# Fetching rows back inside the second attention, one closing pass, and a store for each tile

## The edit

`across_pass` fetches the rows of steps 0 to 6 (28 of every 32) back into `Y` while step 7 is still computed, stores step 7 on two queues and then fetches its rows; only the rows that the 6 tiles need are stored. A new `closing_pass` takes the place of `reorder_pass`, the second `relu_pass` and `add_norm_pass`: norm, feed-forward, norm, sum with `X`, and the next norm, with all gains on VectorE and three chunks of two tiles. Its TensorE program is that of `relu_pass`. In `rotary_stage` each of the last 5 tiles is added to `X` behind its own last sum and stored by a transfer of its own.

```diff
+def closing_pass(nc, tag, E, X, w, const, n_chunks, ch):
...
+        @block.scalar
+        def _(act):
+
+            def root(i, c):
+                act.wait_ge(momented[i], upto(c))
+                nc.scalar.activation(sd[:, i, c, :], mv[:, i, c, :, 1], ACT.Sqrt, bias=const["eps"][:, 0:1]).then_inc(rooted[i], 1)
+
+            for c in range(n_chunks):
+                root(0, c)
+
+            def step(c, p):
+                if has(c - 1, n_chunks):
+
+                    act.wait_ge(y_ps, upto(c - 2))
+                    for j in range(NJ):
+                        act.wait_ge(h_ps, upto(c - 1, NJ, j - NJ + 1))
+                        nc.scalar.activation(hT[:, j, :], ph[:, j, 0:ch * P], ACT.Relu, bias=w["b1"][:, j:j + 1]).then_inc(h_sb, 1)
+                if has(c - 2, n_chunks):
+                    root(1, c - 2)
+                if has(c - 3, n_chunks):
+                    root(2, c - 3)
+                if has(c, n_chunks):
+
+                    act.wait_ge(x_ps, upto(c))
+                    act.wait_ge(h_ps, upto(c - 2, NJ))
+                    nc.scalar.copy(x1T[:, p, :], pa[:, 0:ch * P]).then_inc(x_T, 1)
+
+            lagged(n_chunks, 2, 3, step)
+
+        @block.vector
+        def _(dve):
+
+            def chunk(c):
+                return slice(c * ch, (c + 1) * ch)
+
+            def norm_moments(i, c, x):
+                for t in range(ch):
+                    nc.vector.bn_stats(st[:, i, t, :], x[:, t, :])
+                dve.drain()
+                for t in range(ch):
+                    last = nc.vector.bn_aggr(mv[:, i, c, t, :], st[:, i, t, :])
+                last.then_inc(momented[i], 1)
+
+            def inverse(i, c):
+                dve.wait_ge(rooted[i], upto(c))
+                nc.vector.reciprocal(rs[:, i, c, :], sd[:, i, c, :])
+                dve.drain()
+
+            def norm_gain(i, c, mid, src, gain, out, add):
+
+                inverse(i, c)
+                for t in range(ch):
+                    nc.vector.scalar_tensor_tensor(out=mid[:, t, :], in0=src[:, t, :], scalar=mv[:, i, c, t, 0:1],
+                                                   in1=gain, op0=ALU.subtract, op1=ALU.mult)
+                dve.drain()
+                for t in range(ch):
+                    last = nc.vector.scalar_tensor_tensor(out=out[:, t, :], in0=mid[:, t, :], scalar=rs[:, i, c, t:t + 1],
+                                                          in1=add[:, t, :], op0=ALU.mult, op1=ALU.add)
+                return last
+
+            def first(c):
+                x = E[:, chunk(c), :]
+                norm_moments(0, c, x)
+                norm_gain(0, c, xc, x, w["g1"][:, :], x1[:, c, :, :],
+                          w["o1"][:, :].unsqueeze(1).broadcast_to([P, ch, D])).then_inc(x1_sb, 1)
+
+            def second(c):
+                dve.wait_ge(y_ps, upto(c))
+                nc.vector.tensor_tensor(out=r2[:, :, :], in0=py[:, 0:ch * P].rearrange("p (a n) -> p a n", n=P),
+                                        in1=xb[:, c, :, :], op=ALU.add).then_inc(y_in, 1)
+                dve.drain()
+                norm_moments(1, c, r2)
+                total = X[:, chunk(c), :]
+                norm_gain(1, c, yc, r2, w["g2"][:, :], total, total)
+                dve.drain()
+                norm_moments(2, c, total)
+
+            def onward(c):
+                inverse(2, c)
+                for t in range(ch):
+                    nc.vector.tensor_scalar(E[:, c * ch + t, :], X[:, c * ch + t, :], mv[:, 2, c, t, 0:1], rs[:, 2, c, t:t + 1],
+                                            ALU.subtract, ALU.mult)
+
+            for c in range(n_chunks):
+                first(c)
+            dve.drain()
+            nc.vector.tensor_tensor(out=xb[:, :, :, :].rearrange("p c t d -> p (c t) d"),
+                                    in0=x1[:, :, :, :].rearrange("p c t d -> p (c t) d"),
+                                    in1=w["b2"][:, :].unsqueeze(1).broadcast_to([P, rows, D]), op=ALU.add)
+            nc.vector.tensor_tensor(out=X[:, 0:rows, :], in0=X[:, 0:rows, :],
+                                    in1=w["o2"][:, :].unsqueeze(1).broadcast_to([P, rows, D]), op=ALU.add)
+            dve.drain()
+            for c in range(n_chunks):
+                second(c)
+                if c:
+                    onward(c - 1)
+            onward(n_chunks - 1)
...
-def across_pass(nc, E, Q, w, const, prefetch, quads):
+def across_pass(nc, E, Q, home, w, const, prefetch, quads, plain):
...
+        stored_last, home_in, home_last = k.sem("stored_last"), k.sem("home_in"), k.sem("home_last")
+        ROWS = W32 - G
+        NEED = NTD * P // W32
+
+        def store_row(eng, s, g, done):
+            eng.dma_start(quads[g, 0:NEED, s, :], Q[W32 * g:W32 * g + NEED, s, :]).then_inc(done, 16)
+
+        def fetch_last(eng, b):
+            lo = W32 * b + ROWS
+            eng.dma_start(home[lo:lo + G, 0:NTD, :], plain[lo:lo + G, 0:NTD, :]).then_inc(home_last, 16)
...
-            for s in range(NS):
+            for s in range(NS - 1):
                 sp.wait_ge(y_sb, upto(s))
                 for g in range(G):
-                    sp.dma_start(quads[g, 0:W32, s, :], Q[W32 * g:W32 * g + W32, s, :]).then_inc(stored, 16)
+                    store_row(sp, s, g, stored)
+            sp.wait_ge(stored, 16 * G * (NS - 1))
+            for b in range(P // W32):
+                rows = slice(W32 * b, W32 * b + ROWS)
+                sp.dma_start(home[rows, 0:NTD, :], plain[rows, 0:NTD, :]).then_inc(home_in, 16)
+            sp.wait_ge(y_sb, NS)
+            for g in range(G // 2):
+                store_row(sp, NS - 1, g, stored_last)
+            sp.wait_ge(stored_last, 16 * G)
+            for b in range(P // W32 // 2):
+                fetch_last(sp, b)
             sp.wait_ge(fetched, 16 * len(prefetch))
-            sp.wait_ge(stored, 16 * G * NS)
+            sp.wait_ge(home_in, 16 * P // W32)
+            sp.wait_ge(home_last, 16 * P // W32)
...
+            act.wait_ge(y_sb, NS)
+            for g in range(G // 2, G):
+                store_row(act, NS - 1, g, stored_last)
+            act.wait_ge(stored_last, 16 * G)
+            for b in range(P // W32 // 2, P // W32):
+                fetch_last(act, b)
+            act.wait_ge(home_last, 16 * P // W32)
...
-        across_pass(nc, B, Q, weights.w, const, weights.feed("sa", "pf"), quads)
-        reorder_pass(nc, "C_u_", [], [(E[:, 0:NTD, :], plain[:, 0:NTD, :])])
-        relu_pass(nc, "C_g_", E, weights.f, const, n_chunks=NTD // 2, ch=2)
+        across_pass(nc, B, Q, E, weights.w, const, weights.feed("sa", "pf"), quads, plain)
+        closing_pass(nc, "C_g_", E, X, weights.f, const, NTD // 2, 2)
...
+            for i in range(n_out):
+                sp.wait_ge(out_sb, i + 1)
+                sp.dma_start(out[i * P:(i + 1) * P, :], X[:, i + 1, :]).then_inc(stored, 16)
+            sp.wait_ge(stored, 16 * n_out)
...
+                if t >= n_items - n_out:
+                    dve.drain()
+                    nc.vector.tensor_tensor(out=X[:, tile[t], :], in0=X[:, tile[t], :], in1=R[:, tile[t], :],
+                                            op=ALU.add).then_inc(out_sb, 1)
...
-            window_stage(nc, Y, window, order, const)
-        add_norm_pass(nc, "n2_", X, Y, NTD, True)
-        rotary_stage(nc, Y, rotary, tables, const)
-        add_pass(nc, X, Y)
-        store_pass(nc, X, out, stored)
+            window_stage(nc, Y, X, window, order, const)
```

More of the change, by code:

```diff
@@ L114, in fetch @@
     sp.wait_ge(arrived, 16 * len(moves))
[L117 to L180, removed]
 def moments(nc, dve, st, mv, src, n=CH):
@@ L374, in _, with step @@
                     first_gain(c + AHEAD)
+def closing_pass(nc, tag, E, X, w, const, n_chunks, ch):
+    NJ = F1 // P
+    rows = n_chunks * ch
+    with ExitStack() as ctx:
+        k = Kit(nc, ctx, tag)
+        st, mv = k.sb("st", [P, 3, ch, 6]), k.sb("mv", [P, 3, n_chunks, ch, 2])
+        sd, rs = k.sb("sd", [P, 3, n_chunks, ch]), k.sb("rs", [P, 3, n_chunks, ch])
+        xc, yc = k.sb("xc", [P, ch, D]), k.sb("yc", [P, ch, D])
+        x1, xb = k.sb("x1", [P, n_chunks, ch, D]), k.sb("xb", [P, n_chunks, ch, D])
+        x1T = k.sb("x1T", [P, 2, ch * P])
+        hT = k.sb("hT", [P, NJ, ch * P])
+        r2 = k.sb("r2", [P, ch, D])
+        pa = k.ps("pa", [P, CW])
+        ph = k.ps("ph", [P, NJ, CW])
+        py = k.ps("py", [P, CW])
+        momented = [k.sem(f"momented{i}") for i in range(3)]
+        rooted = [k.sem(f"rooted{i}") for i in range(3)]
+        x1_sb, x_ps, x_T = k.sem("x1_sb"), k.sem("x_ps"), k.sem("x_T")
+        h_ps, h_sb, y_ps, y_in = k.sem("h_ps"), k.sem("h_sb"), k.sem("y_ps"), k.sem("y_in")
+        block = ctx.enter_context(nc.Block())
+        @block.tensor
+        def _(pe):
+            def step(c, p):
+                one = has(c - 1, n_chunks)
+                if one:
+                    pe.wait_ge(x_T, upto(c - 1))
+                    for j in range(NJ):
```

(41 more changed lines are left out.)

## The computation

```python
x = x + _L0_attn_ref(_layernorm(x), ...)     # global attention
x = x + _L0_ffn_ref(_layernorm(x), ...)      # fp4 feed-forward
x = x + _L1_attn_ref(_layernorm(x), ...)     # two window attentions with relu feed-forwards
x = x + _L1_ffn_ref(_layernorm(x), ...)      # six layers of rotary window attention and gelu
return x

def _ffn(x, w1, b1, w2, b2, g, b):           # in _L1_attn_ref, after each _mha
    h = jax.nn.relu(x @ w1 + b1)
    return _layernorm(h @ w2 + b2 + x, g, b)

# _L1_attn_ref: nl = 32, d = 128, _mha ends in _layernorm(out + x, g, b)
x = enc_input.reshape(-1, nl, d)
x = _mha(x, la_...); x = _ffn(x, lf_...)
x = x.reshape(b, l // nl, nl, d).transpose(0, 2, 1, 3).reshape(-1, l // nl, d)
x = _mha(x, sa_...); x = _ffn(x, pf_...)
out = x.reshape(b, nl, l // nl, d).transpose(0, 2, 1, 3).reshape(b, l, d)
```

## Baseline

| what | value |
|---|---|
| median time, lowest of 3 | 1857.69 us, 1857.4 us |
| the profiled execution: its time, span of its slowest core | 1855.08 us, 1853.3 us |
| spans of the 8 cores | 1838.8 to 1853.3 us |
| busy share of the span: PE, DVE, ACT, POOL | 87%, 76%, 77%, 32% |
| 1202 to 1210 us: busy us of PE, DVE, ACT, POOL; granted clock | 0.00, 0.19, 0.17, 0.00; 0.68 |
| 1210 to 1237 us: the same | 15.60, 11.43, 8.82, 8.68; 0.75 |
| 1237 to 1243 us: the same | 0.00, 4.54, 0.30, 0.00; 0.50 |
| 1243 to 1275 us: the same | 25.15, 20.51, 14.75, 23.72; 0.85 |
| 1275 to 1815 us: the same | 513.07, 437.55, 482.37, 411.82; 0.99 |
| 1815 to 1853 us: the same | 23.14, 8.40, 17.82, 3.10; 0.65 |
| fetch of 384 KB into `Y`, issue to landing | 3.2 us |
| store of 320 KB to `out`, issue to landing | 2.6 us |
| store of 16 KB to `reorder`, issue to landing | 1.5 us |
| feed-forward stage, DVE, a chunk: sum of two tiles; statistics and their aggregate; reciprocal; subtract and multiply | 0.42; 0.49 and 0.25; 0.17; 0.60 us |
| the same, ACT: square root; ACT: four relus | 0.28; 1.71 us |
| the same, POOL: one of the two gain steps | 0.72 us |

### Profiler output for the unedited kernel

The page is one execution under the profiler, slowest core; times in us unless marked ns, Lnnn a source line. Parts: engine busy times, 40 slices in busy tenths (PEclk is TensorE's granted clock), DMA queues, the critical chain, the costliest instruction groups (busy, mean ns, idle before and its releaser), DMA issues. The chain is left out here.

```text
span 1853.3 us, 53767 instructions; the slowest of 8 cores (1838.8 to 1853.3 us)
## 1 busy us (share of the span) xinstructions
PE 1610.1 (87%) x22173; PEld 1000.5 (54%) x22173; DVE 1409.1 (76%) x2270; ACT 1427.9 (77%) x2655; POOL 590.4 (32%) x844
## 2 busy tenths in 40 slices
PE   4799999999999983687886699748999999999996
PEld 2233333333333342576775478534777776777775
DVE  6899999999999956777642545447787887888872
ACT  3599999999999983476754367525898998998985
POOL 1000000000000001222221400037687786877870
PEclk8799999999999996899998899969999999999997
DMA  4400010010000005000002210011010101110000
GB/s 116 137 2 2 1 37 2 2 37 1 2 2 2 2 1 150 2 2 2 2 2 49 63 17 7 7 44 26 12 41 14 39 24 39 25 50 14 2 2 8
DMA packets 62243, 45.95 MB, mean 25 GB/s; under 512 B 27172, under 2 KB 57320, under 8 KB 61232
## 3 DMA queue, kind: packets, MB, share of 16 engines
q1 hardware_dynamic: 60416, 41.73, 8.2%
q10 hardware_dynamic: 1584, 0.79, 0.2%
HBM read 34.31 MB, written 8.19 MB: 23 GB/s over the span
## 5 line engine op out<-in xcount | busy, mean ns | idle before, releaser
L896 DVE TENSOR_REDUCE fa_mxb<-fa_pM 128x2 f32<-128x1024 f32 x512 | 587.7, 1216 | 23.3 <-PE fa_pM L767 23.2
L884 ACT ACTIVATE fa_pexp<-fa_pS 128x512 f32<-128x512 f32 x1024 | 546.3, 596 | 38.2 <-PE fa_pS L809 20.3
L823 PE MATMUL fa_pO<-fa_pexp,A_vst 128*32 128x256 f32 x4096 | 329.9, 391 | 7.0 <-ACT fa_oS L873 5.4
L809 PE MATMUL fa_pS<-A_qst,A_kst 51*128 51x256 bf16 x2048 | 274.8, 274 | 2.6 <-ACT A_qst L861 2.3
L767 PE MATMUL fa_pM<-A_kst,A_qst 51*128 51x512 bf16 x1024 | 251.4, 389 | 20.9 <-DVE fa_mxb L896 7.2
L809 PEld LDWEIGHTS fa_pS<-A_qst,A_kst 51*128 51x128 bf16 x2048 | 94.2, 95 | 227.9 <-ACT fa_pexp L884 186.1
L706 POOL CAST fa_mpart<-fa_mx 128x8 bf16<-128x8 f32 x32 | 6.3, 198 | 573.0 <-DVE fa_mx L900 573.0
L2469 POOL TENSOR_TENSOR D_qc<-D_qc,D_qs 128x256 f32<-128x256 f32 x256 | 178.0, 728 | 3.4 <-DVE D_ss L2369 3.2
L823 PEld LDWEIGHTS fa_pO<-fa_pexp,A_vst 128*32 128x32 f32 x4096 | 83.3, 108 | 133.4 <-issue 77.4
L2095 PE MATMUL D_pj<-D_wqk,D_xs 128*128 128x512 f32 x256 | 141.1, 640 | 5.3 <-DVE D_xs L2356 3.0
L2504 POOL TENSOR_TENSOR D_qn<-D_qc,D_rn 128x512 f32<-128x512 f32 x128 | 129.4, 1042 | 0.2 <-POOL D_qc L2469 0.2
(11 more groups left out here) (298 smaller groups left out, 3211.9 us busy)
## 6 DMA issues: line engine op xcount, KB each, us to landing
D_wqk<-L_ffn_Wqkv SPq DMA_DIRECT2D x6, 1024.0 KB, 6.2
stack_parts<-A_parts SPq DMA_DIRECT2D x24, 192.0 KB, 3.4
D_wv<-L_ffn_Wqkv SPq DMA_DIRECT2D x6, 512.0 KB, 7.0
D_wo<-L_ffn_Wo SPq DMA_DIRECT2D x6, 512.0 KB, 3.9
A_qst<-stack_parts SPq DMA_DIRECT2D x12, 192.0 KB
A_kst<-stack_parts SPq DMA_DIRECT2D x12, 192.0 KB
D_w<-L_ffn_W SPq DMA_DIRECT2D x6, 341.0 KB
stack_parts<-A_parts SPq DMA_DIRECT2D x24, 64.0 KB, 1.8
```

The costliest lines, as they stand in the source:

```text
L809: last = nc.tensor.matmul(score_bank(i)[:, half * QS:(half + 1) * QS], kst[rows, par, j // 2, keys], qst[rows, par, j // 2, q0:q0 + QS], s ...
L823: last = nc.tensor.matmul(pO[32 * j:32 * j + 32, to], vst[:, n // NQ % 2, 2 * kt + half, j, :], pe_[:, kt % 2, j, cols], start=(kt == 0 an ...
L884: nc.scalar.activation(pe_[:, kt % 2, j, :], score_bank(place["scores", n, kt, j]), ACT.Exp, scale=float(HD0) ** -0.5).then_inc(e_sb, 1)
L896: nc.vector.tensor_reduce(mxb[:, n % 2, qt, 2 * jj:2 * jj + 2, kb], pair_bank(i), AX.X, ALU.max).then_inc(max_sb, 1)
```

## A guess before measuring

The prediction took the three changed places as bound by latency, with TensorE 95% busy in the long rotary part. Its terms, 2.5 + 5.2 + 2.4 - 0.3 = 9.8 us less, gave 1848 us, range 1844 to 1853.

## Timing with the edit

Run time stayed within half a per cent, down by 0.34%.

The kernel after took 0.9966 of the time of the kernel before, with a 95% interval of 0.9951 to 0.9981. That is 6.3 us less (3.5 to 9.1); the prediction had 9.8 us less. The profiled execution took 1848.01 us, its slowest core 1846.2 us; it is the fastest of the four compared (1848.0 to 1853.8), and by the ratio the kernel after stands at 1851.4 us. On a second chip the same two kernels gave 0.9964 (0.9945 to 0.9984), 6.7 us. Executions in which one die of the chip held a clearly lower clock are left out of these ratios, for both kernels.

A forecast was written before the change was run, and what follows sets the result against it.

The forecast's parts named there:

- The bridge: From the second attention's last sum to the feed-forward's first statistics: 7.8 us become about 5.3, taking away 2.5 us.
- The closing pass: From the feed-forward's first statistics to rotary's first matmul, 33.4 us before: rotary starts near 1238, taking away 5.2 us.
- the first chunk's feed-forward result comes about 1 us earlier: In the closing pass: result at 1222.99 comes about 1 us earlier, as VectorE writes the normed input itself, not GpSimd.
- The end: From the last feed-forward sum to the store's issue, 2.4 us: one drain and a 0.3 us add remain; 2.4 us less.
- The adds in rotary: In rotary, where TensorE is the busier: four earlier adds on VectorE cost about 0.3 us.
- The way to the other side: VectorE the closing pass's only worker, four-row fetch no faster, rotary starting at lower clock: 1862 us; no separate chance given.

## Looking back

### Why the prediction was right, and where it missed

**The main cause of the gain.** Three chains of waits became shorter: 2.3 us between attention and feed-forward, 2.4 us in the closing pass and 2.0 us at the end, 6.7 together, less 1.5 us that the rotary part took longer. That is 5.2 us by the stages, where 6.3 us were measured (3.5 to 9.1; 6.7 on a second chip). The first and the last were seen again with each part alone (5.56 us in place of 7.85, 3.44 in place of 5.46), at the size they have in the whole; the closing pass alone gave 1.7 us. Alone, though, the change of the attention brought no time that can be seen (ratio 0.9988, 0.9964 to 1.0011): the pass and rotary behind it took 2.0 us more. The forecast time, 1848 us in a range of 1844 to 1853, was met at 1851.4 us by the ratio; the forecast gain of 9.8 us lies outside the measured interval, and that one execution took 1848.0 is luck.

**The bridge.** Forecast: 7.8 us become 5.3, since 28 of 32 rows are back before the last step ends. Measured: 7.85 become 5.58. Right; two small transfers one behind the other and one boundary cost 0.3 us more than estimated.

**The closing pass.** Forecast: 33.4 us become 28.1, 5.2 less. Measured: 32.5 become 30.1, 2.4 less. The step that failed is "the first chunk's feed-forward result comes about 1 us earlier": it came 1.4 us later by the medians (13.65 us into the pass against 12.25). VectorE did write the normed input 1 us earlier, and TensorE transposed it 3.2 us into the pass, in place of 4.2. But ScalarE's program took the roots of all three chunks ahead of the first copy from PSUM. Before, VectorE began a chunk's norm every 2.0 to 2.4 us, as GpSimd did the gain, and the third root came little later than the transposes (done at 4.9 us, copy at 5.4); now it is every 2.6 to 3.1 us, the third aggregate comes at 6.2 to 6.5 us, and the copy of a chunk that has been ready since 3.9 us comes at 6.7. With the third root moved behind that copy, the first result came at 10.94 us and the pass took 27.4 us, a step of 5.1 us from before: about the forecast gain. But it comes otherwise than forecast: 1.3 us at the first result, as the copy lost its small wait too, and 3.8 us behind it. The Trainium skill, "Perfetto Trace Analysis", section "Tensor Engine Instruction (MATMUL, LD_WEIGHTS)", says that ScalarE, VectorE and GpSimd take their work strictly in order; this trace agrees, with 3.23 us of TensorE idle behind such a root. Part of the size was a core: the slowest core before, on which the forecast rested, ran its first 16 matrices of the second layer in 2.92 us at the lower clock, and its first result came at 13.1 us where the median was 12.25. The rest of the step held: the chunks followed 4.76 and 5.07 us apart where about 5 were forecast, and from the first result to rotary 16.5 us passed in place of 20.3.

**The end.** Forecast: 2.4 us less. Measured: 2.0. One add and one drain took the place of a boundary and an add of five tiles, as said; but the forecast took away the whole 2.4 us from the last sum to the store's issue, and 0.7 us of them stayed; the smaller store gave 0.4 back (3.0 us from its issue to the end of the span, against 3.4).

**The adds in rotary.** Forecast: 0.3 us. With the end alone rotary took 594.1 us against 594.8: no cost.

**Rotary.** Nothing more was forecast to move in it, and it took 1.5 us longer, which two profiles of the kernel after also differ by. What moved clearly are TensorE's stops. By the medians, and counted from rotary's start, the first of its 32 items was done 1.5 us earlier, and the sixteenth 2.8 us later. TensorE stopped for 0.9 to 2.5 us, mostly within the 128 small matmuls of an item's attention scores (1.5 us in all), at two to six places of a core, for nothing that the profile shows as a wait; the sum went from 4.1 to 6.7 us. The change of the attention alone raised it to 6.5, the closing pass alone to 6.2, the end alone left it at 3.9, and with no weight fetches behind layer 1 it stayed at 6.1: neither the adds nor the weight transfers make it. All 273 stops in eight profiles stand at numbers of TensorE's instructions that lie multiples of 256 apart, to within one, and the sum follows how many instructions stand ahead of rotary: 27,730 in the two kernels with about 4 us, 27,726 or 27,722 in the six with 6.1 to 6.7. Each pass that the change takes away ahead of rotary takes 4 of them, so TensorE waits for the next block of instructions at other places of the same code. The Trainium skill, "Runtime: NRT & Kernel Launch", section "Instruction fetch mechanics", says that an engine's instructions come in blocks of 16 KiB, 256 instructions, and that the cost of crossing a boundary is mostly hidden. The trace agrees on the blocks (176 packets of 16 KB for 45,200 instructions of TensorE) and on "mostly": of the 68 block ends in rotary 3 to 5 stop a core for over 0.9 us, in the mean of its cores. Here they cost 4 to 7 us together. Why these few and not the others was not found.

**The way to the other side.** The prediction named 1862 us, with VectorE as the pass's only worker, a fetch that takes as long as the whole did, and rotary at a lower clock. The first is half true (from the first result on, VectorE paces the pass), the second did not happen. The third happened in other runs: with the third root moved behind the copy, with the closing pass alone and with no later weight fetches, a pair of cores had 0.81 of the clock for 151 to 161 us near rotary's start, and rotary then took some 17 us longer there; the kernel before, too, had executions with a pair of cores at a lower mean clock.

### What to carry to other kernels

Where work moves from one engine to another, look at every in-order program that waits for the engine that got it: a wait that cost little (here 0.5 us) becomes the critical one (2.8 us) when its signal comes 0.6 to 0.7 us later per chunk. A prologue that gathers all its roots ahead of the first copy is such a place; keep only as many ahead as the next engine needs. In a part bound by latency, price a change by its stage on the median of the cores, not on the slowest core alone: here that core was 0.9 us off in one stage for its clock. Taking away instructions ahead of a long part moves the places where the engine waits for its next block of instructions, even if the part's own code is unchanged: here that was worth 2 to 3 us of stops.

### What the runs showed of the hardware

- A pair of neighbouring cores can run the start of a dense part at a granted clock of 0.81 and stay there. With the third root moved behind the copy, core 4, with core 5 beside it, had it for 161 us at a stretch from 1248.6 us on, while core 7 had 1.00 from 1262 to 1275 us and 0.99 from 1275 to 1400. Rotary took 613 us in place of 592.5 to 598.4. It ended in the middle of the work, at 1409.4 us, with TensorE busy for all of the 5 us in which it rose. Two other kernels had such a pair too (cores 2 and 3, cores 6 and 7). What decides which pair is held was not found. The Trainium skill, "TensorE: Matmul & The Clock Gate", knows a third state of the clock at 13/16 that takes a whole die and holds while the load lasts. The trace agrees on the value (0.81), not on the rest: two of the four cores of the die were held, and the load outlasted the state.
- TensorE can stop for 0.9 to 2.5 us inside a group of independent matmuls, waiting for instructions: 1.52 us after 107 of 128. All 273 such stops in rotary lie a multiple of 256 instructions apart in TensorE's program, to within one, and TensorE went on 2.2 to 3.5 us after the last instruction packet ahead of the stop had started. With the same TensorE program in rotary, the sum of such stops on the median core went from 3.9 to 6.7 us between the kernels run here.
